# Projecting two tiles ahead of the second group's transposes, and taking a tile's rotated remainders one tile later

**Profiler page.** How to read it: one execution, slowest core, us unless ns; L and a number is a source line. 1 busy time by engine, 2 the same in 40 slices (tenths; PEclk the granted TensorE clock), 3 DMA queues, 4 the chain that set the end, 5 groups by cost and what they waited for, 6 DMA issues and landing times.

```text
span 847.2 us, 14581 instructions
## 1 busy us (share of the span) xinstructions
PE 679.8 (80%) x4824; PEld 576.0 (68%) x4824; DVE 620.0 (73%) x1531; ACT 483.8 (57%) x1132; POOL 371.9 (44%) x602
## 2 busy tenths in 40 slices
PE   5059999963748999999999999999996509999992
PEld 4049999961436766667666776666775408999992
DVE  5527567537888999999999999999977715666653
ACT  2216456421267878888888887887862304564540
POOL 1611321213436666667666666666640351212211
PEclk9999999995987999999999999999998558999996
DMA  9874566951000000000000000000000034654305
GB/s 194 288 259 154 163 214 208 209 195 62 0 0 1 2 1 2 2 1 1 1 1 2 1 2 1 1 2 1 2 2 0 26 113 124 219 168 137 132 11 161
DMA packets 47805, 64.86 MB, mean 77 GB/s; under 512 B 4230, under 2 KB 41226, under 8 KB 47744
## 3 DMA queue, kind: packets, MB, share of 16 engines
q1 hardware_dynamic: 43904, 55.78, 22.0%
q0 software_dynamic: 3840, 8.32, 2.8%
HBM read 47.37 MB, written 18.91 MB: 78 GB/s over the span
## 4 chain that ended last, share of the span: by engine, by line
PE 54%; DVE 16%; ACT 11%; issue 10%; DMA 5%; POOL 3%; SPq 1%; POOLq 0%; DVEq 0%
PE ps L967 8%; ACT exps_ L699 8%; PE ps L928 6%; DVE nmax L1231 5%; PE ps L851 5%; PE ps L852 5%; PE ps L853 5%; PE ps L833 5%; PE ps L834 5%; PE ps L835 5%; PE ps L942 4%; POOL dispatched L489 2%; DMA dispatched<-zeros 2%; DVE exps_ L1251 2%; ACT weightsT L713 2%
## 5 line engine op out<-in xcount | busy, mean ns | idle before, releaser
L699 ACT ACTIVATE exps_<-ps,nmax 128x1024 f32<-128x1024 f32 (+7 forms) x256 | 191.1, 747 | 47.6 <-DVE nmax L1231 46.3
L1231 DVE TENSOR_REDUCE nmax<-ps 128x1 f32<-128x1024 f32 (+7 forms) x256 | 190.6, 745 | 33.3 <-PE ps L929 33.3
L559 POOL TENSOR_SCALAR exps_<-exps_,zlam,zrec 128x1024 f32<-128x1024 f32 (+7 forms) x128 | 120.6, 942 | 119.7 <-DVE zrec L1237 117.8
L928 PE MATMUL ps<-kst,qst 128*128 128x512 f32 (+3 forms) x384 | 131.0, 406 | 24.6 <-ACT exps_ L699 23.7
L967 PE MATMUL ps<-weightsT,vst 128*32 128x128 f32 x1152 | 150.0, 276 | 0.0
L509 POOL DMA_INDIRECT xpert_rows_by_assignment<-ysb,place x48 | 51.5, 1073 | 202.5 <-ACT ysb L634 187.3
L1144 DVE SCALAR_TENSOR_TENSOR hlo<-ps,hhi 128x320 fp32r<-128x320 f32 x128 | 62.9, 492 | 92.4 <-ACT hhi L626 92.4
L967 PEld LDWEIGHTS ps<-weightsT,vst 128*32 128x32 f32 x1152 | 115.6, 110 | 20.2 <-issue 11.0
L626 ACT ACTIVATE hhi<-ps 128x320 fp32r<-128x320 f32 x128 | 56.0, 438 | 112.7 <-PE ps L835 112.7
L851 PE MATMUL ps<-w2hi,hhi 128*128 128x256 f32 x384 | 107.7, 281 | 0.0
L852 PE MATMUL ps<-w2lo,hhi 128*128 128x256 f32 x384 | 106.5, 277 | 0.0
(11 more groups left out here) (142 smaller groups left out, 1235.9 us busy)
## 6 DMA issues: line engine op xcount, KB each, us to landing
w1raw<-in_L_ffn_w SPq DMA_DIRECT2D x16, 1024.0 KB, 5.4
w2raw<-in_L_ffn_w SPq DMA_DIRECT2D x16, 1024.0 KB, 8.4
dispatched<-zeros SPq DMA_DIRECT2D x2, 2570.0 KB, 20.9
dsp<-dispatched SPq DMA_DIRECT2D x16, 257.0 KB, 5.5
rows<-xpert_rows_by_assignment SPq DMA_DIRECT2D x16, 256.0 KB, 4.8
dsp<-dispatched SPq DMA_DIRECT2D x16, 128.5 KB, 5.3
xpert_rows_by_assignment<-zeros SPq DMA_DIRECT2D x1, 2048.0 KB, 9.6
x<-in_L_attn_x SPq DMA_DIRECT2D x2, 512.0 KB, 4.5
```

The source lines that it names most:

```text
L559: pool.tensor_scalar(e1, e1, zlam[:, b:b + 1], zrec[:, b, 1:2], ALU.mult, ALU.mult).then_inc(s_scaled, 1)
L699: act.activation(ex[u % UB][s][:, 0:n], score_region(u, s)[:, 0:n], ACT.Exp, bias=nmax[:, u % UB, s:s + 1], scale=1.0, accum_out=zsum[:, u ...
L928: pe.matmul(o[:, a:b], q, keys, start=True, stop=(b < n))
L1231: dve.tensor_reduce(nmax[:, u % UB, s:s + 1], score_region(u, s)[:, 0:n], AX_X, ALU.max, negate=True).then_inc(s_nm, 1)
```

**Starting point.**

- time, median of 3 runs: 850.73 us (850.03 to 850.8)
- profiled execution, its time and span: 848.98 us, span 847.2 us
- busy: PE, DVE, ACT, POOL: 679.8, 620.0, 483.8, 371.9 us
- granted TensorE clock, 200 to 212 us and 212 to 236 us: 0.51 and 1.00
- group 0 transposed by TensorE, copied by ScalarE: 197.64 to 199.94, to 200.57 us
- TensorE starts projecting tiles 0, 1, 2, 3, 4: 209.55, 212.99, 215.41, 217.88, 222.01 us
- VectorE's products of tile 0 begin; its remainders of tile 7 end: 213.54; 245.91 us

**Reference program.**

```python
x = x + 0.5 * moe(layernorm(x))      # 1024 tokens of 256, 8 experts, top 2
x = x + attn(layernorm(x))           # what the change touches
x = x + 0.5 * moe(layernorm(x))

def attn(x):                         # 16 heads, 4 key-value heads, D = 16
    q = rope((x @ Wq).reshape(1, 1024, 16, 32))
    k = rope((x @ Wk).reshape(1, 1024, 4, 32))
    v = (x @ Wv).reshape(1, 1024, 4, 16)
    # two causal softmaxes a head, the second times lambda subtracted,
    # a softmax over the difference, times v, normed, @ Wo

def rope(t):                         # pairs (re, im) turned by the position's angle
    return stack([re*cos - im*sin, re*sin + im*cos])
```

**Modification.** On TensorE, group 1 is transposed after the projections of tiles 0 and 1, not before them. ScalarE does its part of group 1's layer norm (the square root and the copies of the transposed rows) after the values of tile 1 and ahead of the upper parts of tile 0. VectorE takes the remainders of tile t - 2, not t - 1, behind the products of tile t, and those of tiles 6 and 7 at the end. No operation is added or taken out.

```diff
@@ ScalarE, attention
-                for g in range(NG):
-                    layer_norm(1, g)
+                layer_norm(1, 0)
                 for t in range(NT):
                     values(t)
+                    if t == 1:
+                        layer_norm(1, 1)
                     if t >= 1:
                         first_parts(t - 1)
@@ TensorE, attention
-                for g in range(NG):
-                    transposed_chunks(1, g)
+                transposed_chunks(1, 0)
                 for t in range(NT):
+                    if t == 2:
+                        transposed_chunks(1, 1)
                     if t % GT == 0:
                         pe.wait_ge(s_xnT, DC * (NG + t // GT + 1))
@@ VectorE, attention
                 for t in range(NT):
                     terms(t)
-                    if t >= 1:
-                        second_parts(t - 1)
+                    if t >= 2:
+                        second_parts(t - 2)
+                second_parts(NT - 2)
                 second_parts(NT - 1)
```

**Outcome.** Run time went down by 0.97%.

The kernel took 841.56 us (median of 4 runs, 841.0 to 842.23) against 850.38 us (4 runs, 847.7 to 850.8). The ratio is 0.9903, 95% interval 0.9881 to 0.9925: about 8.2 us faster by the ratio. The profiled execution took 841.0 us with a span of 839.2 us.

What follows compares the result with a forecast made beforehand. The prediction took VectorE to bound the kernel where the change acts. Its terms, 3 - 1.3 + 7.5, gave about 9 us gained: 841.7 us, range 838 to 846.5.

Steps and rivals of the forecast that it cites:

- the remainder end as the addition ends: VectorE's ktok remainder beside GpSimd's addition: 1.75 us instead of 0.42 alone, ending as that addition ends; the two do not overlap.
- products of tile 0 begin sooner: VectorE before its first rotation products: about 3 us gained of the 5.17 us it idles waiting for the first projection.
- shorter operations: VectorE's period falls from 3.99 to near 2.8 us, saving 1.2 us over some six tiles, about 7.5 us.
- idle between: Tile 2's projection waits for ScalarE behind tile 0's upper parts: perhaps 1.3 us lost.
- The early start: ScalarE's root for group 1 reaches VectorE some 2 us later; normalizing ends near 210.4 instead of 208.4, and rotations start there.
- the wait ahead of tile 2: Tile 2's projection waits for ScalarE, behind tile 0's upper parts, costing perhaps 1.3 us.
- The end kept a wait: In the tail, GpSimd's last addition meets the next-to-last remainders and roughly keeps its wait; no size given.

**Why the prediction held, and where one term was off.**

**The main cause.** For each tile of 128 tokens VectorE multiplies queries and keys by cosine and sine (the products), GpSimd adds the products, ScalarE copies rounded upper parts out of the sum, and VectorE subtracts these from it (the remainders, first on qtok, then on ktok). Before, GpSimd's addition of a tile started right behind that tile's products and met VectorE's remainders of the tile before, of which the one on ktok took 1.75 us instead of 0.42. The two ran one after the other: an addition that started at 225.98 us, inside the remainder on qtok, ended at 227.89, 1.91 us long instead of 1.54; the ktok remainder begun at 226.43 ended at 228.18. The prediction had the remainder end as the addition ends; it ended 0.29 us behind it, which leaves the sum as it was. With the remainders taken one tile later, the addition waits for them to free its buffer, runs beside the next products, and takes 1.55 us while the remainder takes 0.41. A period of VectorE, from one tile's products to the next tile's, fell from 3.99 to 2.83 us. That order alone, without the early projection, made the kernel 0.73% faster (843.18 against 848.98 us); the early projection alone gave 0.30% (846.82 us).

The Trainium skill, "SBUF — State Buffer", section "SBUF: two separate sides", says that VectorE and GpSimd share one pair of SBUF ports as an exclusive lock: a VectorE operation with two SBUF inputs and a GpSimd operation that reads SBUF block one another for a whole instruction. By that rule the remainders, which read two operands from SBUF, collide, and the products, which read one of theirs from PSUM, do not. The trace agrees: beside an addition the ktok remainder took 1.75 us against 0.42 alone, the product on 512 columns 0.68 or 0.69 us either way.

**It takes both, the separation and the lag.** When the addition waited for the previous tile's remainders in the old order, the ktok remainder fell to 0.42 us but VectorE waited 0.97 us a tile for the upper parts, a period of 3.72 us and no clear gain (847.82 against 848.98 us). When the lag stayed but a third buffer let the addition start early, the remainder went back to 1.75 us and the period to 4.0 us (846.5 us, 0.65% or 5.4 us slower than the change; about 1 us of that is a longer wait for TensorE ahead of tile 2, 3.79 us against 2.76). The lag gives addition and upper parts a whole period to finish. Even that is just enough: ahead of tiles 4 and 6 VectorE waits 0.24 and 0.25 us for ScalarE's copy of the values, which stands behind the upper parts. The wait for the buffer, which looks like a cost, holds the addition out of VectorE's way.

**The sum, on VectorE.** All times are in us; the period saved is counted as busy time from tile 0's products to tile 7's last remainder.

| term | predicted | the two traces |
|---|---|---|
| products of tile 0 begin sooner | 3 | 3.12: 9.44 to 6.32 behind the group's last variance step (204.10; 204.28) |
| shorter operations | 7.5 | 7.66: 30.83 to 23.17 busy |
| idle between | -1.3 | -2.64: 1.54 to 4.18 |
| sum | about 9 | 8.14; spans 847.2 to 839.2, 8.0; by the ratio 8.2 |

The time forecast, 841.7 us, lies 0.14 us from the measured 841.56, and that is luck: the gain by the ratio was 0.8 us under the 9 forecast, and the runs of the kernel before alone ranged from 847.7 to 850.8 us. The 7.5 us for shorter operations is luck in part too. The prediction took 1.2 us over some six tiles, which is 7.2. In the traces six ktok remainders of 1.75 us became one, about 6.7 us in five tiles, and the remaining 1 us came mostly from tile 0's remainder on qtok, which also met an addition and took 1.87 us before and 0.68 after; the prediction does not name it.

**The early start came as reckoned.** The forecast was that ScalarE, which must copy two tiles' values first, gives VectorE the square root of the second group of four tiles some 2 us later, and that normalizing ends near 210.4 us. The root ran at 208.07 instead of 205.74 us, normalizing ended at 210.69, and the products began at 210.60 instead of 213.54.

**The term that was off is the wait ahead of tile 2.** The prediction put it at 1.3 us and blamed ScalarE, busy with tile 0's upper parts. It was 2.76 us, and ScalarE, free at 215.00 us, itself idled 1.53 us for TensorE. TensorE had waited 0.95 us for VectorE's products of tile 0, and then tile 2's query projection took 3.39 us against 1.88 for tile 3: the granted clock was 1.00 from 208 to 211.6 us and 0.61 on average from 211.6 to 216. Before the change the same four matmuls stood in an unbroken stretch and took 1.98 us, with the granted clock at 0.99 or above. The 1.51 us between the two projections is the part that was missed; without it the wait would by this estimate have been near the predicted 1.3 (2.76 - 1.51 = 1.25), and ScalarE would have been free just as the projection ended. This is read from the trace; no run removed the low clock alone. Much of the 3.12 us gained at the start was lost again there.

**The end kept a wait, as forecast.** GpSimd's last addition meets the remainders of the tile before the last (1.75 us for the one on ktok), and VectorE waits 0.93 us for the last upper parts, where it waited 0.72 before.

**What to carry to other kernels.**

Where a VectorE operation that reads two operands from SBUF is several times longer in one place than in another, look at what GpSimd runs then: if the one ends just behind the other, order them so that GpSimd lies beside VectorE work that reads PSUM, as the products here do. Keep the wait that holds them apart, and give the chain between them a period's slack, since neither paid here without the other. When work for TensorE is drawn forward, price the gap that it leaves behind: the projections after it may run at the low clock, as they did in all three traces with the early projection (3.39, 3.78 and 3.78 us for tile 2's queries, against 1.98 before the change).

**What the runs showed of the hardware that was not expected.**

TensorE's clock fell after short rests. In the changed kernel it was idle 1.86 us, busy 1.74 with the transposes at a granted clock of 1.00, idle 0.95, and then projected tile 2 at the low level, 1.2 GHz. How long it stayed there differed: the changed kernel was back at 1.00 from 216 us on, while with the early projection alone the windows of TensorE still show it low at 217 us, with TensorE busy since 212.48 (stretch in us, its length, busy time and instructions, granted clock, DMA share, GB/s):

```profile
211.00:212.00 1.00, 0.52 (x5) 0.84 0.00 0
212.00:213.00 1.00, 0.52 (x1) 0.50 0.00 0
...
217.00:218.00 1.00, 1.00 (x3) 0.50 0.00 0
218.00:219.00 1.00, 1.00 (x3) 0.75 0.00 0
```

There tile 3's query projection took 2.46 us against 1.88, and with the change plus a third buffer for the sums, where the granted clock was also 0.50 until 218 us, 2.41 us. Part of what the early projection is worth is therefore decided by the clock of the next two tiles. What decided when the clock rose, no run shows.

By the traces GpSimd held up VectorE outside the additions too, in an operation that reads only one operand. The step on a group's variance (128x4) took 0.17 us for the first group and 1.61 us for the second: before the change it ran from 204.10 to 205.71 us, while GpSimd filled kst with zeros, in two operations, from 198.62 to 205.69. It took 1.61 us in all six traces, and ended within 0.03 us of the fill each time. VectorE's additions of the experts' rows, which read two operands from SBUF, kept their 0.47 to 0.48 us beside the same fill, which reads nothing. Before the change this step stood on the way to the first projection, so moving the fill might, by an estimate from these rows (1.61 - 0.17), have brought the first products up to 1.44 us forward without the early projection; no run tried it.
